# Experts: the list of tokens by place built with one-hot matrices and matmuls, and tile buffers in the output's memory

## The chip, the cores and the metric

The kernel runs on one core of a Trainium2 chip. The metric is the device time of one execution in microseconds. Five engines work beside each other and meet at semaphores: TensorE (PE, with its weight loads shown apart as PEld), VectorE (DVE), ScalarE (ACT), GpSimd (POOL) and SyncE (SP, which here issues DMAs). Each engine works off its own instructions in the order in which they are written.

## The reference

Two layers over 1024 tokens (2 batches of 512) of width 512: a selective state-space layer, a mixture of experts, attention, and a set of gated low-rank adapters. The change is inside the mixture of experts:

```python
def _moe_forward(x, gate_w, w_gate_up, w_down, shared_w_gate_up, shared_w_down):
    x2 = x.reshape(-1, orig_shape[-1])                      # 1024 x 512
    gu_s = x2 @ shared_w_gate_up.T                          # shared expert: 512 inner
    g_s, u_s = jnp.split(gu_s, 2, axis=-1)
    shared_out = jax.nn.silu(g_s) * u_s @ shared_w_down.T
    probs = jax.nn.softmax(x2 @ gate_w.T, axis=-1)          # 16 experts
    topk_vals, topk_idx = jax.lax.top_k(probs, 2)
    topk_vals = topk_vals / jnp.sum(topk_vals, axis=-1, keepdims=True)
    combine = jnp.sum(one_hot(topk_idx, 16) * topk_vals[..., None], axis=1)
    gu = jnp.einsum('th,eih->eti', x2, w_gate_up)           # routed experts: 128 inner
    g, u = jnp.split(gu, 2, axis=-1)
    out_e = jnp.einsum('eti,ehi->eth', jax.nn.silu(g) * u, w_down)
    moe_out = jnp.einsum('eth,te->th', out_e, combine)
    return (moe_out + shared_out).reshape(orig_shape)
```

Each token goes to two of 16 experts, so there are 2048 pairs of a token and an expert. The kernel computes only those pairs.

## The kernel before, in words

`moe_phase` (L1158 to L1577) is one phase of the program; a barrier stands before and after it. It has three parts.

**The shared expert** is treated as four experts of 128 inner columns (`EB` = 4), each over two halves of the tokens: eight units `u` = 0 to 7, each 24 matmuls on PE (L1312 to L1330: 12 into `pg`, the gate, and 12 into `pu`, the up part). Every weight is split into two parts, `gu[0]` (rounded, by ACT, `high`) and `gu[1]` (the rest). The rest of the first expert's `gu` is made by DVE, the rest of experts 1 to 3 by POOL (`low`, L1428 to L1431). Before the first unit of an expert PE waits for that rest (`gul`, L1320). After each unit ACT applies silu, DVE multiplies (`af`, L1551), ACT rounds (`a[0]`, L1409) and DVE makes the rest (`a[1]`, L1556).

**The routing** stands between the units. The pairs are laid out in places: 31 tiles (`NT`) of 128 places, each tile with tokens of one expert only. DVE counts the pairs of each expert (`counts`, after unit 0), computes the place of each pair (`places`, before unit 2, result `at_u`), and the expert of each tile (`owners`, before unit 3, result `owner_u`). Then the list by place, which token stands in a place, is made through DRAM: SP has written zeros to `slot_dram` (L1261), POOL scatters the token numbers with 16 indirect DMAs (L1438; `low(3)` is written after the eighth of them, L1440), SP waits for all of them (L1265), reads the list back (L1266), PE transposes it (L1332) and DVE turns it into integers, `slot_u` (L1560). SP issues its DMAs in program order, so the loads of tiles 3 and later (L1267) stand behind its wait for the scatters.

**The routed tiles.** For each tile POOL gathers 128 token rows (`xg`, L1446, `NX` = 3 buffers), PE transposes them (`turn`), ACT copies them out (`keep_x`), PE multiplies with the tile's expert (`gate_up`), ACT and DVE make the activation, PE turns it (`turn_act`) and multiplies with the down weights (`down`), DVE copies the result (`keep_y`, L1539, `NY` = 3 buffers `yt`) and SP stores it to `y_dram` (L1256). The order on PE is written out by hand (L1339 to L1346): `gate_up(t+1)`, `turn_act(t)`, `turn(t+2)`, `down(t-1)`. SP loads each tile's weights into a ring of `NW` = 7 buffers, of which the first four hold the shared expert's weights at first (`routed`, L1240). Before the first `turn`, PE waits for the list, for the silu and for `af` of all eight units (L1333 to L1335).

At the end PE multiplies the shared expert's activations with its down weights into `f_acc`, the phase's output, and POOL gathers the rows of `y_dram` back by pair (`yg`, L1453), which DVE weighs and adds to `f_acc` (L1576).

Of the kernel before, what the change touches and what calls it, by code (L numbers as in the profile page):

```python
# [36 lines left out]
NW, NX, NY = 7, 3, 3  # L37
# [1120 lines left out]
def moe_phase(nc, w_gu, w_dn, route_par, xn_dram, slot_dram, y_dram, route_dram, xT, ident, f_acc):  # L1158
# [3 lines left out]
    with ExitStack() as ctx:  # L1162
# [11 lines left out]
        par = sb("par", [P, 16 + TT + 32 + P])  # L1174
        io, tok, io32, below = (par[:, i:j] for i, j in ((0, 16), (16, 16 + TT), (16 + TT, 48 + TT), (48 + TT, 48 + TT + P)))
        allone = sb("allone", [P, P])
        none = sb("none", [32, P])
# [10 lines left out]
        at_u = sb("at_u", [P, 2 * TT], U32)  # L1188
        past = sb("past", [P, 32, NR])
        owner = sb("owner", [P, 32])  # L1190
        owner_u = sb("owner_u", [P, 32], U32)
        slots = sb("slots", [32, P])
        slot_u = sb("slot_u", [P, 32], U32)
        xg = sb("xg", [P, NX, DM])
# [5 lines left out]
        yt = sb("yt", [P, NY, DM])  # L1200
        yg = [sgl[:, 0], sgl[:, 1], af[:, 0], af[:, 1]] + [xg[:, i] for i in range(NX)]
# [9 lines left out]
        ld_par, cst, hot, ranked, link, at_done, owner_done, none_st, sent, ld_slot, slot_t, slot_d = (sem(n) for n in (  # L1211
            "ld_par", "cst", "hot", "ranked", "link", "at_done", "owner_done", "none_st", "sent", "ld_slot", "slot_t", "slot_d"))
# [8 lines left out]
        units = [(e, b) for e in range(EB) for b in range(NB)]  # L1221
        pairs = [(i, j) for i in range(TT) for j in range(2)]
# [6 lines left out]
        def _(sp):  # L1229
# [45 lines left out]
        def _(pe):  # L1275
# [58 lines left out]
            pe.wait_ge(sl_d, len(units))  # L1334
            pe.wait_ge(af_d, len(units))  # L1335
# [11 lines left out]
            down(NT - 1)  # L1347
            pe.wait_ge(dnl, EB)
# [10 lines left out]
        def _(act):  # L1359
# [42 lines left out]
            high(0)  # L1402
            high(1)
            for u, (e, b) in enumerate(units):
                act.wait_ge(gp, u + 1)
                act.wait_ge(af_d, max(u - 1, 0))
                act.activation(sgl[:, b, :], pg[:, b, :], ACT.Silu).then_inc(sl_d, 1)
                act.wait_ge(af_d, u + 1)
                act.activation(a[0][:, e, b * L:(b + 1) * L], af[:, b, :], ACT.Copy).then_inc(ah_d, 1)  # L1409
                if b == 1 and e + 2 < EB:  # L1410
                    high(e + 2)
            keep_x(0)
            keep_x(1)
            silu(0)
            for t in range(NT):
# [4 lines left out]
                if t + 2 < NT:  # L1420
                    keep_x(t + 2)
            for i in range(TT):
# [34 lines left out]
        def _(dve):  # L1457
# [9 lines left out]
            dve.memset(none[:], 0.0).then_inc(cst, 1)  # L1467
# [5 lines left out]
            for j in range(2):  # L1473
                dve.tensor_tensor(oh[:, j], io.unsqueeze(1).to_broadcast([P, TT, NR]),
# [21 lines left out]
            def places():  # L1496
# [7 lines left out]
                dve.tensor_copy(at_u[:], at[:].rearrange("p j i -> p (j i)")).then_inc(at_done, 1)  # L1504

            def owners():

                then(dve.tensor_tensor(past[:], io32.unsqueeze(2).to_broadcast([P, 32, NR]),
# [34 lines left out]
            for u, (e, b) in enumerate(units):  # L1543
                if u == 2:
                    places()
                elif u == 3:
                    owners()
# [4 lines left out]
                if u == 0:  # L1552
                    counts()
                dve.wait_ge(ah_d, u + 1)
# [4 lines left out]
            dve.wait_ge(slot_t, 1)  # L1559
            dve.tensor_copy(slot_u[:], px[:, 1, 0:32]).then_inc(slot_d, 1)  # L1560
# [8 lines left out]
            keep_y(NT - 1)  # L1569
            for n, (i, j) in enumerate(pairs):  # L1570
# [876 lines left out]
def build_program(nc, x, w_small, small_bias, a_log, route_par, ident_dram, w_pieces,  # L2447
# [6 lines left out]
    slot_dram = scratch("slot_dram", (32 * P, 1))  # L2454
# [7 lines left out]
    with ExitStack() as ctx:  # L2462
# [13 lines left out]
        moe_phase(nc, w_gu, w_dn, route_par, xn_dram, slot_dram, y_dram, route_dram, xT, ident, x1)  # L2476
# [9 lines left out]
def layouts(d):  # L2486
# [37 lines left out]
    def by_place(w):  # L2524
# [10 lines left out]
        "route_par": np.concatenate([np.tile(np.arange(16), (P, 1)), np.arange(T).reshape(TT, P).T, np.tile(np.arange(32), (P, 1)),  # L2535
# [35 lines left out]
```

## Time and profile before

| | us |
|---|---|
| median of 3 runs (1600.76 to 1602.91) | 1602.06 |
| the profiled execution | 1600.2 |
| its span in the trace | 1598.4 |
| PE busy over the span | 1436.8 (90%) |
| DVE busy | 1144.9 (72%) |
| POOL busy | 797.7 (50%) |
| ACT busy | 654.9 (41%) |
| first matmul of the expert phase, from the span's start | 921.76 |
| last addition of the expert phase starts | 1119.88 |

Times in the trace are counted from the span's start. A row of the timeline gives start, duration, engine, line, operation, output and inputs, the shape, how many instructions the row merges, and in brackets how long the engine stood idle before it and what it was waiting for. In the table by windows "PEclk" is the granted TensorE clock as a share of 2.4 GHz and "DMA share" the mean busy share of the 16 DMA engines. Matmuls overlap in the pipeline, so the distance between two starts tells the pace, not the duration of one.

### The profile page before, as it was taken

What the parts mean: (1) busy time and instruction counts of PE and PEld (TensorE: products, weight loads), DVE (VectorE), ACT (ScalarE), POOL (GpSimd) and SP (SyncE); (2) the same over time, 40 slices, a digit from 0 to 9 for tenths busy, and PEclk for the clock granted to TensorE, in tenths of its full rate; (3) what the DMA queues carried; (4) which work ended last, traced back from release to release, by engine and by line L of the source; (5) the groups of instructions that cost most, each with busy time, mean ns of one, the idle gap of its engine ahead of it and who ended that gap; (6) DMA issues with size and microseconds to landing.
All of it is one profiled execution on the core that took longest, in us unless ns stands there. A gap on an engine that the chain in (4) does not pass through costs nothing. (4 is left out here: it accounts for less than half of the span.)

```text
span 1598.4 us, 25885 instructions
## 1 busy us (share of the span) xinstructions
PE 1436.8 (90%) x8249; PEld 1071.9 (67%) x8249; DVE 1144.9 (72%) x1879; ACT 654.9 (41%) x1230; POOL 797.7 (50%) x657
## 2 busy tenths in 40 slices
PE   4799999999999999999999785998388778999598
PEld 3577877788788877887788574776265433444487
DVE  5797888988978899889888651555688566754132
ACT  4344434433444344333443131552334166757321
POOL 3167566666675766666755634324473222323422
PEclk8899999999999999999999997999599788999799
DMA  5243334323322333333232043996345334431331
GB/s 180 80 135 91 93 111 122 99 89 106 127 86 92 118 113 98 94 103 125 86 106 67 30 137 119 361 395 192 128 149 192 87 101 132 156 114 71 128 109 50
DMA packets 90706, 198.54 MB, mean 124 GB/s; under 512 B 13824, under 2 KB 28032, under 8 KB 90240
## 3 DMA queue, kind: packets, MB, share of 16 engines
q1 hardware_dynamic: 86352, 185.20, 35.9%
q0 software_dynamic: 4272, 12.33, 2.4%
q8 instruction: 41, 0.67, 0.2%
q14 instruction: 41, 0.34, 0.1%
HBM read 167.37 MB, written 34.12 MB: 126 GB/s over the span
## 5 line engine op out<-in xcount | busy, mean ns | idle before, releaser
L925 DVE SCALAR_TENSOR_TENSOR ss_cv<-ss_pp,ss_cpar,ss_cv 128x511 f32<-128x511 f32 (+2 forms) x288 | 214.5, 746 | 28.2 <-ACT ss_cv L775 20.7
L945 DVE TENSOR_TENSOR_SCAN ss_Lm<-ss_daz,ss_id 128x1024 f32<-128x1024 f32 x64 | 194.8, 3043 | 0.4
L73 PE MATMUL ss_pp<-xT,wx 128*128 128x512 f32 x384 | 159.8, 416 | 13.2 <-PEq L62 8.9
L2209 DVE CUSTOM_DVE_ANT_0 at_junk<-at_p,at_mask 128x128 bf16<-128x128 f32 (+3 forms) x256 | 113.4, 483 | 67.8 <-PE at_p L1990 56.3
L74 PE MATMUL ss_pp<-xT,wx 128*128 128x512 f32 x384 | 151.3, 394 | 0.0
L75 PE MATMUL ss_pp<-xT,wx 128*128 128x512 f32 x384 | 150.9, 393 | 0.0
L1093 POOL TENSOR_TENSOR ss_CD<-ss_din,ss_Cc 128x1024 f32<-128x1024 f32 x48 | 121.9, 2541 | 21.6 <-ACT ss_Cc L795 21.6
L1120 POOL TENSOR_TENSOR ss_rstd<-ss_var,ss_half 128x1 f32<-128x1 f32 x64 | 67.4, 1053 | 116.8 <-DVE ss_var L1004 116.2
L2098 ACT ACTIVATE at_PT<-at_p 128x512 f32<-128x512 f32 (+3 forms) x256 | 98.2, 434 | 49.8 <-PE at_p L2009 47.5
L1107 POOL TENSOR_TENSOR ss_z<-ss_zf,ss_z 128x512 fp32r<-128x512 f32 x64 | 102.4, 1601 | 28.6 <-ACT ss_z L841 28.5
L73 PE MATMUL ss_pt<-ss_wo,ss_z 128*128 128x512 f32 x256 | 107.7, 421 | 2.3 <-POOL ss_z L1107 2.3
L775 ACT ACTIVATE ss_cv<-ss_pp,ss_cpar 128x512 f32<-128x512 f32 x96 | 74.0, 771 | 85.6 <-PE ss_pp L75 85.6
L689 PE MATMUL ss_py<-ss_M,ss_xdt 128*64 128x128 f32 x1024 | 101.9, 281 | 2.2 <-DVE ss_var L1004 2.2
L73 PE MATMUL ss_pp<-xT,wg 128*128 128x512 f32 x256 | 102.8, 402 | 0.0
L75 PE MATMUL ss_pt<-ss_wo,ss_z 128*128 128x512 f32 x256 | 101.2, 395 | 0.0
L74 PE MATMUL ss_pt<-ss_wo,ss_z 128*128 128x512 f32 x256 | 101.0, 394 | 0.0
L73 PEld LDWEIGHTS ss_pp<-xT,wx 128*128 128x128 f32 x384 | 72.6, 189 | 42.2 <-issue 18.7
L1990 PE MATMUL at_p<-at_KS,at_QS 96*128 96x128 bf16 (+3 forms) x256 | 81.5, 335 | 21.2 <-DMA at_KS<-k_stack 14.4
L75 PE MATMUL ss_pp<-xT,wg 128*128 128x512 f32 x256 | 100.5, 392 | 0.0
L74 PE MATMUL ss_pp<-xT,wg 128*128 128x512 f32 x256 | 99.9, 390 | 0.0
L689 PEld LDWEIGHTS ss_py<-ss_M,ss_xdt 128*64 128x64 f32 x1024 | 67.2, 136 | 44.4 <-issue 31.1
L835 ACT ACTIVATE ss_ysq<-ss_y 128x512 f32<-128x512 f32 x64 | 40.0, 625 | 113.8 <-PE ss_py L709 78.4
(340 smaller groups left out, 3736.7 us busy)
## 6 DMA issues: line engine op xcount, KB each, us to landing
ss_daz<-daz_dram SPq DMA_DIRECT2D x64, 512.0 KB, 3.7
ss_stage<-w_pieces SPq DMA_DIRECT2D x102, 256.0 KB, 2.7
ss_din<-din_dram SPq DMA_DIRECT2D x48, 512.0 KB, 5.2
mo_raw_gu<-w_gu SPq DMA_DIRECT2D x34, 512.0 KB, 5.3
mo_raw_dn<-w_dn SPq DMA_DIRECT2D x35, 256.0 KB, 7.6
y_dram<-mo_yt SPq DMA_DIRECT2D x31, 256.0 KB, 6.5
at_QS<-q_stack SPq DMA_DIRECT2D x16, 384.0 KB, 4.9
at_KS<-k_stack SPq DMA_DIRECT2D x16, 384.0 KB, 7.8
```

Of the source, the lines that this page charges most:

```text
L73: pe.matmul(out, lhs[0], rhs[0], start=start, stop=False)
L74: pe.matmul(out, lhs[0], rhs[1], start=False, stop=False)
L75: return pe.matmul(out, lhs[1], rhs[0], start=False, stop=stop)
L689: last = pe.matmul(dst, xdt[:, j, h * PH:(h + 1) * PH], M[:, j % 2, h, :], start=True, stop=(j == 0))
L775: act.activation(cv[:, m % 2, :], pp[:, m % 2, :], ACT.Identity, scale=cpar[:, m, KC - 1:KC], bias=cpar[:, m, KC:KC + 1]).then_inc(acc, 1)
L925: dve.scalar_tensor_tensor(cv[:, m % 2, i:], pp[:, m % 2, :L - i], cpar[:, m, KC - 1 - i:KC - i], cv[:, m % 2, i:], ALU.mult, ALU.add).the ...
L945: dve.tensor_tensor_scan(Lm[:, j % 2, :], daz[:, j % 2, :], id8[:].rearrange("p h t -> p (h t)"), 0.0, ALU.mult, ALU.add).then_inc(scan, 1)
L1093: pool.tensor_tensor(CD[:, q], din[:, q], Cc[:, b, j * P:(j + 1) * P].unsqueeze(1).to_broadcast([P, HG, P]), ALU.mult).then_inc(cd_d, 1)
L1107: pool.tensor_tensor(z[1][:, j % 2], zf[:], z[0][:, j % 2].bitcast(F32), ALU.subtract).then_inc(zl_d, 1)
L1990: pe.matmul(p1[:, n % 3, 0:(i + 1) * P], QS[q][0:KB, h, i * P:(i + 1) * P], KS[q][0:KB, h, 0:(i + 1) * P], start=True, stop=True).then_inc ...
L2098: act.activation(PT[:, k % PR, off[j]:off[j] + w], p2[:, n % 3, 0:w], ACT.Exp, scale=HD ** -0.5).then_inc(ex_d, 1)
L2209: dve.tensor_tensor_reduce(junk[:, n % 2, 0:c], p1[:, n % 3, 0:c], mask[:, L - c:L], 1.0, NEG, ALU.add, ALU.max, mx[:, w % 2, i, h:h + 1]) ...
```

## The change

The list by place is made on the chip. DVE splits each pair's place into its tile and its row in the tile (four small instructions at the end of `places`), and makes two one-hot matrices (`inverse`): `in_tile` [128 x 16 x 32], which holds the token's number in the column of its tile, and `in_row` [128 x 16 x 128], which has a one in the column of its row. PE adds 16 products of them into one PSUM tile, 128 rows by 32 tiles, just before unit 4 (`slots`), and DVE turns that into `slot_u` after unit 4. The scatters, the zero fill, the read back and the waits for them are gone. `owners` moves to unit 0, `places` to unit 1, `inverse` stands in unit 2, each now between the unit's `af` and its `a[1]`. POOL's `low(3)` follows `low(2)` directly. SP issues all tiles' loads in one loop after `owner_done`.

The weight ring `NW` grows from 7 to 9, the gather ring `NX` from 3 to 5. `xg`, `yt` and `in_row` lie in `f_acc`, which is written only at the end: `xg` in rows 0 to 4, `yt` in rows 5 to 7, `in_row` in rows 0 to 3. The last gathers use the `rdn` buffers in place of `xg` (8 buffers, before 7). `FIRST` equals the number of units, so the loops over `range(FIRST, len(units))` are empty.

```diff
-NW, NX, NY = 7, 3, 3
+NW, NX, NY = 9, 5, 3
...
-        xg = sb("xg", [P, NX, DM])
+        xg, yt = f_acc[:, 0:NX, :], f_acc[:, NX:NX + NY, :]
+        in_row = f_acc[:, 0:4, :].rearrange("p i (a n) -> p (i a) n", n=P)
...
-        yg = [sgl[:, 0], sgl[:, 1], af[:, 0], af[:, 1]] + [xg[:, i] for i in range(NX)]
+        yg = [sgl[:, 0], sgl[:, 1], af[:, 0], af[:, 1]] + [rdn[i][:, j].bitcast(F32) for i in range(2) for j in range(2)]
...
+        FIRST = len(units)
...
             for e in range(EB):
                 shared(e)
-            sp.wait_ge(cst, 2)
-            sp.dma_start(slot_dram.rearrange("(s p) o -> s (p o)", p=P), none[:]).then_inc(none_st, 16)
             sp.wait_ge(owner_done, 1)
-            for t in range(NW - EB):
-                routed(t)
-            sp.wait_ge(sent, 16 * 2 * TT)
-            sp.dma_start(slots[:], slot_dram.rearrange("(s p) o -> s (p o)", p=P)).then_inc(ld_slot, 16)
-            for t in range(NW - EB, NT):
+            for t in range(NT):
                 routed(t)
                 if t >= NW - 1:
                     keep(t - NW + 1)
...
+            def slots():
+
+                pe.wait_ge(in_tiles, 1)
+                for n in range(2 * TT):
+                    last = pe.matmul(px[:, 1, 0:32], in_row[:, n, :], in_tile[:, n, :], start=n == 0, stop=n == 2 * TT - 1)
+                last.then_inc(slot_p, 1)
...
+                if u == 4:
+                    slots()
...
-            pe.wait_ge(ld_slot, 16)
-            pe.transpose(px[:, 1, 0:32], slots[:], ident[0:32, 0:32]).then_inc(slot_t, 1)
+            for u in range(FIRST):
+                shared(u)
             pe.wait_ge(slot_d, 1)
...
                 act.wait_ge(dp, i + 1)
+                if i >= NX:
+                    act.wait_ge(y_st[i - NX], 16 * len(range(i - NX, NT, NY)))
                 act.activation(f_acc[:, i, :], pd[:, i % 2, :], ACT.Copy).then_inc(f_d, 1)
...
             low(1)
             low(2)
-            pool.wait_ge(at_done, 1)
-            pool.wait_ge(none_st, 16)
-            for n, (i, j) in enumerate(pairs):
-                pool.indirect_dma_start(slot_dram, bass.IndirectOffsetOnAxis(ap=at_u[:, j * TT + i:j * TT + i + 1], axis=0),
-                                        tok[:, i:i + 1], None).then_inc(sent, 16)
-                if n == TT - 1:
-                    low(3)
+            low(3)
             pool.wait_ge(slot_d, 1)
...
-                dve.tensor_copy(at_u[:], at[:].rearrange("p j i -> p (j i)")).then_inc(at_done, 1)
+                flat = at[:].rearrange("p j i -> p (j i)")
+                then(dve.tensor_copy(at_u[:], flat))
+                then(dve.tensor_scalar(tile_u[:], at_u[:], 7, None, ALU.logical_shift_right))
+                then(dve.tensor_copy(tile_of[:], tile_u[:]))
+                then(dve.scalar_tensor_tensor(row_of[:], tile_of[:], -float(P), flat, ALU.mult, ALU.add))
+
+            def inverse():
+
+                every = [P, 2 * TT, 32]
+                then(dve.tensor_tensor(in_tile[:], io[:, 0:32].unsqueeze(1).to_broadcast(every), tile_of[:].unsqueeze(2).to_broadcast(every), ALU.is_equal))
+                for j in range(2):
+                    part = in_tile[:, j * TT:(j + 1) * TT, :]
+                    then(dve.tensor_tensor(part, part, tok.unsqueeze(2).to_broadcast([P, TT, 32]), ALU.mult))
+                every = [P, 2 * TT, P]
+                dve.tensor_tensor(in_row, io.unsqueeze(1).to_broadcast(every), row_of[:].unsqueeze(2).to_broadcast(every), ALU.is_equal).then_inc(in_tiles, 1)
...
-            for u, (e, b) in enumerate(units):
-                if u == 2:
-                    places()
-                elif u == 3:
-                    owners()
+            def shared(u):
+
+                e, b = units[u]
                 dve.wait_ge(up, u + 1)
...
                 dve.tensor_tensor(af[:, b, :], pu[:, b, :], sgl[:, b, :], ALU.mult).then_inc(af_d, 1)
                 if u == 0:
                     counts()
+                    owners()
+                elif u == 1:
+                    places()
+                elif u == 2:
+                    inverse()
                 dve.wait_ge(ah_d, u + 1)
...
-            dve.wait_ge(slot_t, 1)
-            dve.tensor_copy(slot_u[:], px[:, 1, 0:32]).then_inc(slot_d, 1)
+                if u == 4:
+                    dve.wait_ge(slot_p, 1)
+                    dve.tensor_copy(slot_u[:], px[:, 1, 0:32]).then_inc(slot_d, 1)
```

## Rows read from the trace of the kernel before

**Rows 1.** Windows: length; PE, PEld, DVE, ACT, POOL busy; PEclk; DMA share; GB/s.

```profile
963.00:976.00 13.00, 12.67 (x48) 10.01 (x48) 1.67 (x3) 1.83 (x3) 7.66 (x8) 0.88 0.01 0
...
986.40:1000.00 13.60, 11.40 (x46) 9.14 (x47) 2.86 (x8) 4.75 (x12) 3.51 (x4) 0.74 0.53 179
1000.00:1090.00 90.00, 89.08 (x444) 69.44 (x443) 52.01 (x112) 46.11 (x111) 22.97 (x25) 1.00 0.97 365
```

**Rows 2.** Timeline of PE from unit 5's end to the first routed tiles.

```profile
956.44 0.39 PE L75 MATMUL mo_pu<-xT,mo_gu 128*128 128x512 f32 x1
963.00 0.79 PE L73 MATMUL mo_pg<-xT,mo_gu 128*128 128x512 f32 x1 [6.17 <-POOL mo_gu L1430]
...
975.29 0.39 PE L75 MATMUL mo_pu<-xT,mo_gu 128*128 128x512 f32 x1
979.52 0.24 PE L1332 MATMUL mo_px<-ident,mo_slots 32*128 32x32 f32 x1 [3.85 <-DMA mo_slots<-slot_dram]
986.53 1.09 PE L1282 MATMUL mo_px<-ident,mo_xg 128*128 128x128 f32 x4 [6.77 <-DMA mo_xg<-xn_dram,mo_slot_u]
...
995.10 0.27 PE L1302 MATMUL mo_pu<-ident,mo_act_t 128*128 128x128 f32 x1
...
996.54 1.97 PE L1293 MATMUL mo_pg<-mo_raw_gu,mo_xgT 128*128 128x256 f32 x8 [0.73 <-issue]
998.34 0.27 PE L1302 MATMUL mo_pu<-ident,mo_act_t 128*128 128x128 f32 x1
```

**Rows 3.** Timeline of POOL in the shared units and at the first gather.

```profile
937.50 2.40 POOL L1430 TENSOR_TENSOR mo_gu<-mo_raw_gu,mo_gu 128x1024 fp32r<-128x1024 f32 x1 [7.83 <-ACT mo_gu L1371]
...
959.61 0.97 POOL L1438 DMA_INDIRECT slot_dram<-mo_par,mo_at_u  x1 [7.97 <-issue]
960.60 2.35 POOL L1430 TENSOR_TENSOR mo_gu<-mo_raw_gu,mo_gu 128x1024 fp32r<-128x1024 f32 x1
...
980.27 0.98 POOL L1446 DMA_INDIRECT mo_xg<-xn_dram,mo_slot_u  x1 [4.24 <-DVE mo_slot_u L1560]
```

**Rows 4.** Timeline of PE, two tiles of the steady stretch.

```profile
1012.77 1.97 PE L1293 MATMUL mo_pg<-mo_raw_gu,mo_xgT 128*128 128x256 f32 x8
...
1016.01 1.75 PE L1293 MATMUL mo_pg<-mo_raw_gu,mo_xgT 128*128 128x256 f32 x7
```

**Rows 5.** Timeline of ACT in the same stretch.

```profile
1012.07 0.60 ACT L1379 ACTIVATE mo_xgT<-mo_px 128x512 f32<-128x512 f32 x1
```

**Rows 6.** Timeline of PE in the shared units: ranks, and starts of units.

```profile
928.95 0.41 PE L1317 MATMUL mo_px<-mo_prior,mo_allone 128*128 128x144 f32 x2
...
929.34 0.48 PE L73 MATMUL mo_pg<-xT,mo_gu 128*128 128x512 f32 x1
...
940.35 0.39 PE L73 MATMUL mo_pg<-xT,mo_gu 128*128 128x512 f32 x1
...
945.79 0.39 PE L73 MATMUL mo_pg<-xT,mo_gu 128*128 128x512 f32 x1
```

**Rows 7.** Line 331: weight loads; duration ns min/median/max, first and last start.

```profile
L331 PEld LDWEIGHTS sm_pl<-ident,sm_lgT x8: 133/136/138, 41.6 to 42.0; 16*128 16x128 f32 x8
```

**Rows 8.** Timeline of DVE in the shared units.

```profile
937.97 2.48 DVE L1485 TENSOR_TENSOR mo_dn<-mo_raw_dn,mo_dn 128x512 fp32r<-128x512 f32 x1 [0.78 <-ACT mo_dn L1372]
...
941.99 0.17 DVE L1504 CAST mo_at_u<-mo_at 128x16 uint32<-128x16 f32 x1
942.10 0.69 DVE L1551 TENSOR_TENSOR mo_af<-mo_pu,mo_sgl 128x512 f32<-128x512 f32 x1
...
944.10 0.68 DVE L1508 TENSOR_TENSOR mo_past<-mo_par,mo_upto 128x512 f32<-128x512 f32 x1
...
975.72 0.69 DVE L1551 TENSOR_TENSOR mo_af<-mo_pu,mo_sgl 128x512 f32<-128x512 f32 x1 [3.35 <-PE mo_pu L75]
```

**Rows 9.** The page's costliest groups: one slow two-input form of DVE.

```profile
L945 DVE TENSOR_TENSOR_SCAN ss_Lm<-ss_daz,ss_id 128x1024 f32<-128x1024 f32 x64 | 194.8, 3043 | 0.4
```

**Rows 10.** Stores of `yt` to `y_dram`: issue to landing.

```profile
DMA to landing us min/median/max: 2.0/6.5/8.3
```

More of the change, by code:

```diff
@@ L1173, in moe_phase @@
         route_idx, route_wt = route[:, :, 0:2], route[:, :, 2:4]
-        par = sb("par", [P, 16 + TT + 32 + P])
-        io, tok, io32, below = (par[:, i:j] for i, j in ((0, 16), (16, 16 + TT), (16 + TT, 48 + TT), (48 + TT, 48 + TT + P)))
+        par = sb("par", [P, TT + 2 * P])
+        tok, io, below = (par[:, i:j] for i, j in ((0, TT), (TT, TT + P), (TT + P, TT + 2 * P)))
         allone = sb("allone", [P, P])
-        none = sb("none", [32, P])
         oh = sb("oh", [P, 2, TT, NR])
@@ L1188, in moe_phase @@
         at_u = sb("at_u", [P, 2 * TT], U32)
+        tile_u = sb("tile_u", [P, 2 * TT], U32)
+        tile_of = sb("tile_of", [P, 2 * TT])
+        row_of = sb("row_of", [P, 2 * TT])
+        in_tile = sb("in_tile", [P, 2 * TT, 32])
         past = sb("past", [P, 32, NR])
@@ L1210, in moe_phase @@
             "gp", "up", "sl_d", "af_d", "ah_d", "al_d", "guh", "gul", "dnh", "dnl"))
-        ld_par, cst, hot, ranked, link, at_done, owner_done, none_st, sent, ld_slot, slot_t, slot_d = (sem(n) for n in (
-            "ld_par", "cst", "hot", "ranked", "link", "at_done", "owner_done", "none_st", "sent", "ld_slot", "slot_t", "slot_d"))
+        ld_par, cst, hot, ranked, link, in_tiles, owner_done, slot_p, slot_d = (sem(n) for n in (
+            "ld_par", "cst", "hot", "ranked", "link", "in_tiles", "owner_done", "slot_p", "slot_d"))
         got = [sem(f"got{i}") for i in range(NX)]
@@ L1330, in _ @@
                 last.then_inc(up, 1)
-            pe.wait_ge(ld_slot, 16)
-            pe.transpose(px[:, 1, 0:32], slots[:], ident[0:32, 0:32]).then_inc(slot_t, 1)
+            for u in range(FIRST):
+                shared(u)
             pe.wait_ge(slot_d, 1)
-            pe.wait_ge(sl_d, len(units))
-            pe.wait_ge(af_d, len(units))
+            pe.wait_ge(sl_d, FIRST)
+            pe.wait_ge(af_d, FIRST)
             turn(0)
@@ L1347, in _ @@
             down(NT - 1)
+            if FIRST < len(units):
+                pe.wait_ge(act_d, NT)
+                pe.wait_ge(atl_d, NT)
+            for u in range(FIRST, len(units)):
+                shared(u)
             pe.wait_ge(dnl, EB)
@@ L1400, in high_down, with shared @@
                 act.activation(rdn[0][:, t % 2, :], raw_dn[:, n % NW, :], ACT.Copy).then_inc(rdh_d, 1)
-            high(0)
-            high(1)
-            for u, (e, b) in enumerate(units):
+            def shared(u):
+                e, b = units[u]
                 act.wait_ge(gp, u + 1)
@@ L1411, in _ @@
                     high(e + 2)
+            high(0)
+            high(1)
+            for u in range(FIRST):
+                shared(u)
             keep_x(0)
@@ L1421, in _ @@
                     keep_x(t + 2)
+            for u in range(FIRST, len(units)):
+                shared(u)
             for i in range(TT):
                 act.wait_ge(dp, i + 1)
+                if i >= NX:
+                    act.wait_ge(y_st[i - NX], 16 * len(range(i - NX, NT, NY)))
                 act.activation(f_acc[:, i, :], pd[:, i % 2, :], ACT.Copy).then_inc(f_d, 1)
@@ L1542, in _, with shared @@
             low_down(1)
-            for u, (e, b) in enumerate(units):
-                if u == 2:
-                    places()
-                elif u == 3:
-                    owners()
+            def shared(u):
+                e, b = units[u]
                 dve.wait_ge(up, u + 1)
@@ L1558, in _ @@
                     low_down(e + 2)
-            dve.wait_ge(slot_t, 1)
-            dve.tensor_copy(slot_u[:], px[:, 1, 0:32]).then_inc(slot_d, 1)
+                if u == 4:
+                    dve.wait_ge(slot_p, 1)
+                    dve.tensor_copy(slot_u[:], px[:, 1, 0:32]).then_inc(slot_d, 1)
+            for u in range(FIRST):
+                shared(u)
             weigh(0)
@@ L1569, in _ @@
             keep_y(NT - 1)
+            for u in range(FIRST, len(units)):
+                shared(u)
             for n, (i, j) in enumerate(pairs):
```

14 lines of the change are left out of this document (5 added, 9 removed).

## The prediction

> **What bounds the kernel now.** I went from the table by windows to the timelines of PE, POOL, DVE and ACT over the expert phase, and only there, because the diff touches nothing else. In the shared units PE runs its matmuls back to back; a unit takes 945.79 - 940.35 = 5.44 us [rows 6]. It stops twice.
>
> First, unit 6 starts at 963.00 after 6.17 us of waiting for POOL's `gu` rest [rows 2]. That subtraction, `low(3)`, ran at 960.60, directly behind the eighth scatter, and this scatter came only after POOL had stood 7.97 us for nothing that the profile shows [rows 3]: SP and DVE had nothing outstanding for it, so I read it as the queue of POOL's own DMAs being full. The idle time cost speed too. Over units 6 and 7 the granted clock is 0.88 of 2.4 GHz [rows 1], a part of it at the lower level of 1.2, and they take 975.29 - 963.00 + 0.23 (one matmul's pace, 5.44/24) = 12.52 us, 1.64 more than 2 x 5.44.
>
> Second, after unit 7 PE waits for the list: the transpose of the read back list comes at 979.52 after 3.85 us of waiting for that DMA, POOL's first gather starts at 980.27 [rows 3], and the first rows reach PE at 986.53 after 6.77 us more [rows 2]. The ramp behind it is slow: the clock between 986.4 and 1000 is 0.74 [rows 1].
>
> From there a tile takes 1016.01 - 1012.77 = 3.24 us [rows 4]. PE is busy 89.08 of 90 us at full clock, and the DMA engines are busy too, 0.97 [rows 1]. Two things could set this pace, so I looked at what released `gate_up`. ACT's copy of the turned rows ends at 1012.07 + 0.60 = 1012.67 [rows 5] and the next `gate_up` starts at 1012.77: PE waits about 0.2 us per tile for a chain through ACT, not for a weight load. The change leaves this chain as it is.
>
> **The change part by part.** Sums are in the trace's time; the profiled execution took 1600.2 us, 1.8 more than its span, and the median of the runs is 1602.06, another 1.9 more.
>
> *The scatters, the read back and the order on POOL.* `low(3)` now needs only ACT's rounding of the fourth expert, which follows unit 3's `af` (948 at the latest, below); with 2.35 us [rows 3] it ends near 953, far ahead of unit 6. Both PE stalls above and the 1.64 us of low clock go. What is late next is counted below.
>
> *DVE, units 0 to 3.* Instructions of 16 elements take 0.17 us (0.21 with the link to the next), and one of 512 elements with two inputs takes 0.68 [rows 8]: 1.03 ns per element on top of about 0.16. `owners` moved into unit 0 is 1.8 us and ends before unit 1 hands over; the kernel before did the same work in unit 3, and it freed SP at 946; now that is about 934.5. In unit 1 `places` grows by four small instructions, 0.8 us. POOL's `low(2)` runs at this time, and a two-input instruction of DVE that meets it took 2.48 us in place of 0.68 [rows 8]: it ran when POOL's 2.40 us ended [rows 3]. So DVE's two subtractions after `places` end at 941.3 to 942.1, and unit 2's `af`, at 942.10 before, comes no later. Then `inverse`: 0.72 (`in_tile`, 512 elements) + 2 x 0.45 (256 each) + 0.16 + 2048 x 0.00103 = 2.27 (`in_row`), 3.9 us. It ends at 945.9 to 946.7; PE wants it at 945.79, where unit 3 ends. I take a wait of 0.7 us. From below it is 0. From above, if a row of 2048 costs what the scan does per element, 3043/1024 = 2.97 ns [rows 9], `in_row` is 6.1 us and the wait 4.5.
>
> The Trainium skill, SBUF — State Buffer, section Who interferes with whom, says that a VectorE instruction with two SBUF inputs and a GpSimd instruction that reads SBUF shut each other out for a whole instruction; this speaks against putting `places` and `inverse` into these units. The trace agrees (2.48 for 0.68). By the rule the wait is the 0.7; if the two engines ran side by side, DVE would reach unit 2's `af` by 940.5 and the wait would be 0.
>
> *PE, the 16 products (`slots`).* A plain f32 product is two records on PE, as the two rank products show: four records between 928.95 and 929.34, and the matmul behind them lasts 0.48 in place of 0.39, so 0.39 + 0.09 = 0.48 in all [rows 6], 0.12 each. 32 records are 3.8 us on PE's path. From below, eight loads of 128 columns in 0.4 us [rows 7] would make it 32 x 0.05 = 1.6; from above, each record on its own as the single one of 0.24 us [rows 2], 7.7. I stay at 3.8, the nearest shape.
>
> The Trainium skill, TensorE: Matmul & The Clock Gate, section LDWEIGHTS, gives a weight load by its columns over 1.2, 107 ns for 128, however few columns move after it. By that the estimate is 32 x 0.107 = 3.4 us; my row says 3.8.
>
> *Gathers and loads.* The list is read by DVE after unit 4's `af` and `a[1]`, about 957, so five gathers are issued from 957 to 964. PE wants the first rows at 973. Before, issue to use took 986.53 - 980.27 = 6.3 us under the loads of tiles 3 to 6. Cover is 16 us, so the gathers cost nothing; if the 7.97 us stop of POOL came back, still nothing, 957 + 8 + 6.3 = 971. Nine tiles' weights load from 934.5 on, up to the last as soon as `low(3)` frees its buffer; in the kernel before only three tiles were loaded ahead of 978.
>
> *The routed tiles and the end.* Same order on PE, same chain through ACT, same bytes per tile: nothing. At the end POOL's 16 gathers run on with eight buffers for seven: nothing. ACT's wait for `y_st` is for stores that POOL has already waited for.
>
> *Sum.* Unit 4 starts at 945.79 + 0.7 + 3.8 = 950.3. Four units of 5.44 end at 972.05. In the kernel before `af` of unit 7 ended 975.72 + 0.69 [rows 8], 0.89 after PE's unit; with a semaphore 0.94. So `turn(0)` starts at 973.0. From there at full clock: 0.6 (turn) + 0.05 + 0.6 (ACT's copy) + 0.1, then two `gate_up` of 998.34 - 996.54 = 1.80, then 1.44 as from 995.10 to 996.54, then one more 1.80 [rows 2]: 8.2 us to `turn_act(1)`, at 981.2. Before, this stood at 998.34, 11.8 us after the first `turn`. From there on all is alike, so the gain is 17.1 us: span 1581.3, the profiled execution 1583.1, the median 1602.06 - 17.1 = **1585.0**.
>
> **The rivals.**
>
> *A: low clock around the list.* PE now stops about 0.7 us, works through 32 short records, and stops 0.94 us before `turn(0)`. For it: after the stop of 6.17 us the clock was down [rows 1]. Against it: after the 0.73 us stop at 996.54 the next `gate_up` ran at full pace [rows 2]. If it comes, `slots` takes twice 3.8, and the units behind lose the 1.64 of units 6 and 7: 5.4 us. 1590.4.
>
> *B: the DMA engines set the pace of the tiles.* They are 0.97 busy, and the change frees them at the start (nine tiles ahead in place of seven). Then PE could win the 0.2 us per tile back, 28 x 0.2 = 5.6: 1579.4. Against it is the row of ACT, which ends 0.1 us before each `gate_up`.
>
> *C: slower than before.* `yt` keeps three buffers, so a store has three tiles, 9.7 us less the 0.7 of the copy and about 0.3 of issue, 8.7, to land; the slowest now takes 8.3 [rows 10]. Five gathers and nine loads may stand in the queues at once. If stores landed later, `keep_y`, then `down`, would wait, and a tile would take a third of landing plus 1. The gain is gone when a tile takes 3.24 + 17.1/31 = 3.79 us, at landings of 10.4; at 11, a tile of 4.0 and 31 x 0.76 - 17.1 = 6.5 us, 1608.6. Against it: a load and a gather are issued only when a tile frees a buffer, so as many bytes move per tile as before; the rows wait longer in SBUF, not in the queues.
>
> *D: the change doesn't do what it says.* The list is early, but tile 0 still waits for its rows, since POOL's queue stops as it did at the eighth scatter and the five gathers meet the loads. The cover of 16 us would have to be used up and 5 us more: 1590. Against it: the DMA engines moved nothing while PE ran units 6 and 7 (share 0.01 [rows 1]), and POOL has no scatters in its queue.
>
> **How the numbers follow.** The forecast has 0.73, A 0.12, D 0.03, B 0.05, C 0.03, and 0.04 is for what I have not thought of. The forecast's own range: wait 0 and `slots` 1.6 gives 2.9 less, 1582.1; wait 4.5 or `slots` 7.7 (not both) 3.9 more, 1588.9. Taking in A, D and part of B, I say 1580.5 to 1591. About 0.2% (3.2 us) is what a measurement of this kernel can tell from no change; all but C and half of the unknown lie beyond it: faster 0.94, same 0.03, slower 0.03.
>
> **What would show it.** In the changed kernel's timeline of PE: no stop before unit 6; a stop of at most 1 us before the 16 products and 3 to 4.5 us for them; `turn(0)` at 972 to 974; clock 1.00 from there; 3.24 us per tile. POOL: `low(3)` by 953, five gathers from about 957. DVE: `inverse` 3.9 us, `in_row` 2.3. The prediction is wrong if the tiles' pace changes either way, if records of `slots` are more than 0.2 us apart, or if the phase ends less than 11 us earlier than at 1119.88 + 0.75.

## The result and the profile after

The changed kernel takes 1583.24 us (median of 4 runs, 1581.51 to 1586.47) beside 1602.49 for the kernel before (4 runs): a ratio of 0.9882, 95% interval 0.9860 to 0.9904. The forecast was a gain of 17.1 us and a median of 1585.0; the measured gain is 19.25. The same kernel, run once more in a later comparison, gave 1584.52 (6 runs) beside 1599.15 (11 runs), 0.9901 [0.9884, 0.9918], 14.6 us. So the gain is 15 to 19 us by runs, and the trace has to say which part of it is the change.

I compare marks that both traces have, all in us from the start of the span. The expert phase's first matmul stands at 921.76 before and 920.69 after; the second `turn_act` at 998.34 [rows 2] and 982.33. This stretch is thus 76.58 before and 61.64 after: **14.94 less, forecast 17.1**. From there to the last `keep_y` it is 94.56 before and 94.59 after, so the tiles' pace is unchanged. From the last `keep_y` to the last addition of the phase it is 26.98 and 28.49, 1.5 more. The whole span is 18.7 shorter; the rest of that is 1.07 ahead of the phase and 4.2 behind it (477.8 from the end of the last addition to the end of the span, then 473.5), in phases that the change doesn't touch. The last `keep_y` and the last addition, before and after:

```profile
1092.90 0.69 DVE L1539 COPY mo_yt<-mo_pd 128x512 f32<-128x512 f32 x1 [0.46 <-PE mo_pd L75]
1119.88 0.75 DVE L1576 SCALAR_TENSOR_TENSOR x<-mo_sgl,mo_route,x 128x512 f32<-128x512 f32 x1 [0.70 <-DMA mo_sgl<-y_dram,mo_at_u]
```

```profile
1076.92 0.69 DVE L1568 COPY x<-mo_pd 128x512 f32<-128x512 f32 x1 [0.45 <-PE mo_pd L75]
1105.41 0.75 DVE L1614 SCALAR_TENSOR_TENSOR x<-mo_rdn,mo_route,x 128x512 f32<-128x512 f32 x1 [0.64 <-DMA mo_rdn<-y_dram,mo_at_u]
```

The windows of the changed kernel (length; PE, PEld, DVE, ACT, POOL busy; PEclk; DMA share; GB/s):

```profile
945.00:952.00 7.00, 6.78 (x43) 5.79 (x42) 5.22 (x5) 2.10 (x3) 2.37 (x1) 0.85 1.04 410
952.00:973.00 21.00, 21.00 (x91) 17.12 (x89) 4.25 (x7) 4.29 (x7) 4.97 (x5) 0.97 0.38 112
973.00:982.00 9.00, 6.94 (x37) 5.77 (x37) 3.55 (x7) 4.08 (x9) 2.96 (x3) 1.00 0.22 58
982.00:1000.00 18.00, 17.78 (x91) 13.70 (x90) 9.84 (x22) 9.42 (x23) 4.91 (x6) 1.00 0.84 288
1000.00:1070.00 70.00, 69.20 (x345) 54.14 (x346) 40.57 (x86) 35.81 (x85) 16.88 (x18) 1.00 0.95 364
```

PE is busy for the whole of units 5 to 7; both long waits of [rows 2] are gone. The low clock of [rows 1] is gone from the ramp (1.00 for 0.74), but there is a new stretch of it, 0.85, around the 16 products. The last row answers to the steady stretch of [rows 1]: same clock, same load on the DMA engines.

PE's timeline, the phase's first matmul and then from the products to the second `turn_act`:

```profile
920.69 0.76 PE L73 MATMUL mo_pg<-xT,mo_gu 128*128 128x512 f32 x1 [6.36 <-DVE mo_gu L1486]
...
945.95 3.76 PE L1313 MATMUL mo_px<-mo_in_tile,x 128*128 128x32 f32 x32 [0.22 <-DVE x L1533]
949.54 0.48 PE L73 MATMUL mo_pg<-xT,mo_gu 128*128 128x512 f32 x1
949.85 0.56 PE L74 MATMUL mo_pg<-xT,mo_gu 128*128 128x512 f32 x1
950.22 0.63 PE L75 MATMUL mo_pg<-xT,mo_gu 128*128 128x512 f32 x1
950.64 0.63 PE L73 MATMUL mo_pg<-xT,mo_gu 128*128 128x512 f32 x1
...
972.77 0.39 PE L75 MATMUL mo_pu<-xT,mo_gu 128*128 128x512 f32 x1
974.15 1.06 PE L1279 MATMUL mo_px<-ident,x 128*128 128x128 f32 x8 [0.99 <-DVE mo_af L1578]
975.55 3.69 PE L1290 MATMUL mo_pg<-mo_raw_gu,mo_xgT 128*128 128x256 f32 x16 [0.34 <-ACT mo_xgT L1392]
...
980.52 1.97 PE L1290 MATMUL mo_pg<-mo_raw_gu,mo_xgT 128*128 128x256 f32 x8 [0.73 <-issue]
982.33 0.27 PE L1299 MATMUL mo_pu<-ident,mo_act_t 128*128 128x128 f32 x1
```

The 32 records (PE's entries in the trace, two for each product) take 949.54 - 945.95 = 3.59 us, 0.112 each. The matmuls behind them start 0.43 apart and last 0.63, where those of the shared units last 0.39 and start 5.44/24 = 0.227 apart: the clock has fallen to its lower level. `turn(0)` waits for unit 7's `af`, not for rows, and from it to the second `turn_act` it is 8.18 us (11.81 before).

POOL's and DVE's timelines, with the rows that answer to [rows 3] and [rows 8]:

```profile
937.27 2.40 POOL L1452 TENSOR_TENSOR mo_gu<-mo_raw_gu,mo_gu 128x1024 fp32r<-128x1024 f32 x1 [8.60 <-ACT mo_gu L1384]
948.78 2.37 POOL L1452 TENSOR_TENSOR mo_gu<-mo_raw_gu,mo_gu 128x1024 fp32r<-128x1024 f32 x1 [9.11 <-ACT mo_gu L1384]
959.36 1.18 POOL L1462 DMA_INDIRECT x<-xn_dram,mo_slot_u  x1 [8.21 <-DVE mo_slot_u L1593]
```

```profile
937.33 2.37 DVE L1521 TENSOR_SCALAR mo_tile_u<-mo_at_u 128x16 uint32<-128x16 uint32 x1
...
941.37 0.69 DVE L1578 TENSOR_TENSOR mo_af<-mo_pu,mo_sgl 128x512 f32<-128x512 f32 x1
941.97 0.68 DVE L1528 TENSOR_TENSOR mo_in_tile<-mo_par,mo_tile_of 128x512 f32<-128x512 f32 x1
942.68 0.88 DVE L1531 TENSOR_TENSOR mo_in_tile<-mo_in_tile,mo_par 128x256 f32<-128x256 f32 x2
943.60 2.29 DVE L1533 TENSOR_TENSOR x<-mo_par,mo_row_of 128x2048 f32<-128x2048 f32 x1
```

`low(3)` is done at 948.78 + 2.37 = 951.15, 11 us ahead of unit 6 (962.12). `inverse` takes 945.89 - 941.97 = 3.92 us. The first gather leaves POOL 14.8 us ahead of its use. One row was not foreseen: a shift of 16 integers, with a single input (`mo_tile_u`, the first DVE row), took 2.37 us, as long as POOL's `low(2)` beside it.

The stores of `yt`, issue to landing [rows 10], and who waited for them (us in total, times):

```profile
DMA to landing us min/median/max: 2.0/6.0/9.6
...
  POOL mo_sgl L1469: 24.8, 1
  DVE x L1568: 1.1, 1
```

### The profile page after: what moved, and what is told of

The parts are those of the page before. It is cut to its first block and busy times, and to the rows that moved or that the text cites. A ratio compares the mean times of both kernels' runs of the same rounds, so it can differ in the third digit from the quotient of the medians.

```text
span 1579.7 us, 25937 instructions
## 1 busy us (share of the span) xinstructions
PE 1434.6 (91%) x8280; PEld 1071.3 (68%) x8280; DVE 1148.4 (73%) x1885; ACT 655.3 (41%) x1230; POOL 778.6 (49%) x641
## 5 line engine op out<-in xcount | busy, mean ns | idle before, releaser
L945 DVE TENSOR_TENSOR_SCAN ss_Lm<-ss_daz,ss_id 128x1024 f32<-128x1024 f32 x64 | 198.7, 3104 | 0.4
```

Of the source, the lines that this page charges most:

```text
L945: dve.tensor_tensor_scan(Lm[:, j % 2, :], daz[:, j % 2, :], id8[:].rearrange("p h t -> p (h t)"), 0.0, ALU.mult, ALU.add).then_inc(scan, 1)
```

## The experiments

The theory: PE no longer waits for `gu` and the list, which is worth 15 to 17 us; what is missing of the forecast is the price of the 16 products, above all a low clock that they leave behind. The rivals: that the gain is the order of `low(3)` alone, that the larger rings are a part of it, or that the 19 us of the first comparison hold something more.

**Order alone.** The kernel before, with `low(3)` one scatter earlier:

```
-                if n == TT - 1:
+                if n == TT - 2:
```

> The kernel before, with POOL's low(3) written after the seventh scatter in place of the eighth, so that it runs before POOL's long stop. I read the interval from the first matmul of the expert phase to the second turn_act: before 998.34 - 921.76 = 76.6 us, after the change 982.33 - 920.69 = 61.6. Theory (the list ends last, and PE's stop before unit 6 is hidden behind it): the stop of 6.17 us before unit 6 is gone, PE's wait for the list grows by as much, the interval stays 76 to 78, and the time is within 0.2% of before. Rival (the two stops add up, and the order on POOL alone is worth the stop and the 1.64 us of low clock): interval about 69, time 7.8 us less.

Measured: 1598.6 beside 1598.35, ratio 1.0002 [0.9987, 1.0018]. POOL and then PE:

```profile
950.40 0.96 POOL L1438 DMA_INDIRECT slot_dram<-mo_par,mo_at_u  x1 [0.30 <-issue]
951.38 2.41 POOL L1430 TENSOR_TENSOR mo_gu<-mo_raw_gu,mo_gu 128x1024 fp32r<-128x1024 f32 x1
958.92 0.99 POOL L1438 DMA_INDIRECT slot_dram<-mo_par,mo_at_u  x1 [5.12 <-issue]
```

```profile
975.83 0.31 PE L1332 MATMUL mo_px<-ident,mo_slots 32*128 32x32 f32 x1 [8.39 <-DMA mo_slots<-slot_dram]
982.75 1.09 PE L1282 MATMUL mo_px<-ident,mo_xg 128*128 128x128 f32 x4 [6.62 <-DMA mo_xg<-xn_dram,mo_slot_u]
```

The stop before unit 6 is gone, and PE waits 8.39 us for the list in place of 3.85 [rows 2]. The stretch to the second `turn_act` is 72.86, 3.7 less than before, between the two expectations: `low(3)` now runs inside POOL's stop, so that the scatters behind it, and the list, come about 3.7 us earlier. In the times even this can't be seen: the interval leaves room for a gain of 2.1 us at most. The scatters, not the place of `low(3)`, held PE up. The eighth scatter stopped again, 5.12 us behind `low(3)`, at 958.92 where it stood at 959.61 [rows 3], so it doesn't follow the instruction ahead of it. That POOL's queue of DMAs is full there is still only my reading, and no run here tries it. The number of DMAs alone isn't it: the 16 gathers at the end of the kernel before, indirect DMAs of POOL too, start 1.24 to 1.74 us apart without such a stop.

**The buffers alone.** The kernel before with rings of nine and five, the tile buffers in the output's memory, the last gathers in `rdn`, and ACT's wait for `y_st`:

```
-NW, NX, NY = 7, 3, 3
+NW, NX, NY = 9, 5, 3
...
-        xg = sb("xg", [P, NX, DM])
+        xg, yt = f_acc[:, 0:NX, :], f_acc[:, NX:NX + NY, :]
...
-        yt = sb("yt", [P, NY, DM])
-        yg = [sgl[:, 0], sgl[:, 1], af[:, 0], af[:, 1]] + [xg[:, i] for i in range(NX)]
+        yg = [sgl[:, 0], sgl[:, 1], af[:, 0], af[:, 1]] + [rdn[i][:, j].bitcast(F32) for i in range(2) for j in range(2)]
...
+                if i >= NX:
+                    act.wait_ge(y_st[i - NX], 16 * len(range(i - NX, NT, NY)))
```

> The kernel before, with the buffers of the change alone: weight ring 9, gather ring 5, tile buffers in the output's memory, rdn for the last gathers; the list still goes through DRAM. Theory (the buffers are worth nothing, the list is): interval from the first matmul to the second turn_act 75 to 77 us as before (76.6), 3.24 us per tile, time within 0.2% of before. Rival (deeper prefetch is a part of the gain): 3 us or more less. Second question, the end of the phase: from the last keep_y to the last addition it took 26.98 us before and 28.49 after the change; if the buffers of the last gathers cause that, it is about 28.5 here.

Measured: 1599.88 beside 1598.35, ratio 1.0005 [0.9992, 1.0018]; the stretch is 76.53 (76.58 before), the stop before unit 6 6.43. From the last `keep_y` to the last addition it is 28.32, near the 28.5 of the second question; what that shows is weighed below, under the end. And the other way round, the change with the old rings:

```
-NW, NX, NY = 9, 5, 3
+NW, NX, NY = 7, 3, 3
...
-                if i >= NX:
+                if NX <= i < NX + NY:
```

> The changed kernel with the old ring sizes, 7 weight buffers and 3 gather buffers (still in the output's memory). Theory (the buffers are worth nothing): interval from the first matmul to the second turn_act 61 to 63 us as in the changed kernel (61.6), 3.24 us per tile, time as the changed kernel, about 1583 to 1585. Rival (the early list needs the deeper rings): PE waits for rows or weights in the first tiles, interval 64 or more, time 1587 or more.

Measured: 1586.89, ratio 0.9931 [0.9906, 0.9957]; the stretch 61.29, the profiled span 1579.9 (1579.7 with the large rings). In the kernel before, the buffers are worth nothing, in trace and times. In the changed kernel the trace shows nothing for the rings either, but the times leave a few us open: 1586.89 misses the 1583 to 1585 expected and all but reaches the rival's 1587, and the interval lies above the first of the change (0.9860 to 0.9904) and overlaps the second (0.9884 to 0.9918). The medians come from different chips, and the trace is that of the fastest of the four executions (1581.67), so what the others lost isn't shown.

**The change once more**, with nothing altered, to see what of the 19.25 us stays:

> The changed kernel once more, unaltered. Its executions lay between 1581.5 and 1586.5 us, so I want more of them beside the kernel before. Theory (the expert phase is worth about 15 us, 76.6 - 61.6, and what the first comparison showed beyond that, 19.25, lies in other phases and differs from execution to execution): ratio 0.989 to 0.992, 13 to 17 us less; interval from the first matmul to the second turn_act 61 to 62; lower clock in unit 4 again. Rival (the change also helps the phases behind it): 18 to 20 us less again, and the stretch from the last addition to the end of the span, 477.8 before and 473.5 after, is 474 again.

Measured: 1584.52, ratio 0.9901 [0.9884, 0.9918], 14.6 us. The stretch is 61.64 again, to the hundredth, with the low clock at the same place; behind the phase's last addition there are now 477.0 us, as good as the 477.8 of before. Of the 4.2 us that the first trace of the change had won there, 3.5 didn't come back.

**One pass.** The products' inputs in the kernel's rounded 32-bit type, `F32R` (zeros, ones and small integers lose nothing by it), so that each product is one record and not two. `in_row` then lies in the `rdn` buffers, made by two instructions:

```
-        in_tile = sb("in_tile", [P, 2 * TT, 32])
+        in_tile = sb("in_tile", [P, 2 * TT, 32], F32R)
...
-        in_row = f_acc[:, 0:4, :].rearrange("p i (a n) -> p (i a) n", n=P)
...
+        in_row = [r[:].rearrange("p i (a n) -> p (i a) n", n=P) for r in rdn]
```

> The changed kernel with the one-hot matrices written as fp32r, so that each of the 16 products is one record on PE in place of two; in_row lies in the rdn buffers and is made by two instructions of 1024 elements. In the changed kernel the 32 records took 3.6 us and unit 4 behind them ran its first half at the lower clock (7.14 us for 5.44). Theory (the run of narrow products is what lowers the clock, and shorter means less): products 1.9 us, unit 4 5.4 to 6.3, interval 61.6 less 2 to 3.4. Rival (the clock falls for another reason, such as the stop of 0.2 us ahead of them): products 1.9, unit 4 still 7.1, interval 61.6 less 1.5 to 1.9. If records cost the same per product whatever their number, products stay 3.6.

Measured: 1578.1 (4 runs), ratio 0.9876 [0.9851, 0.9902]; the stretch is 58.54, 3.1 less than in the change. PE:

```profile
946.51 1.96 PE L1313 MATMUL mo_px<-mo_in_tile,mo_rdn 128*128 128x32 f32 x16 [0.28 <-DVE mo_rdn L1534]
948.32 0.48 PE L73 MATMUL mo_pg<-xT,mo_gu 128*128 128x512 f32 x1
...
949.10 0.39 PE L73 MATMUL mo_pg<-xT,mo_gu 128*128 128x512 f32 x1
```

16 records take 1.81 us, 0.113 each, so the price is that of the record. PE also stopped 0.28 us for DVE, as in the change, and the clock stayed at its upper level: unit 4 takes 5.55 us.

**Spread.** The change, with two products behind each step of unit 4 in place of 16 in a row:

```
-                if u == 4:
-                    slots()
...
+                    if u == 4:
+                        slots(2 * k)
```

> The changed kernel with the same 32 records, but two of the 16 products after each group of three matmuls of unit 4 in place of all before it. Theory (a run of narrow products with nothing between is what lowers the clock): no lower clock in units 4 and 5, records cost what they did (3.6 us in all), interval 61.6 less 1.7, about 59.9. Rival (the stop of 0.2 us or the time at which the clock is looked at sets the drop): the drop is there as before, interval 61.6. Other rival: going to and fro between wide and narrow matmuls costs more than 0.12 us each, unit 4 longer than 5.44 + 3.8.

Measured: 1582.47 (4 runs), ratio 0.9886 [0.9865, 0.9907]. The stretch is 58.58, less than the 59.9 expected; 1.1 us of its 3.1 less than the change lie in units 0 to 3, ahead of the products.

```profile
948.56 0.53 PE L1314 MATMUL mo_px<-mo_in_tile,x 128*128 128x32 f32 x4
948.92 0.48 PE L73 MATMUL mo_pg<-xT,mo_gu 128*128 128x512 f32 x1
```

Unit 4 takes 956.90 - 947.88 = 9.02 us = 5.44 + 32 x 0.112: the same 32 records, no wait for DVE, no matmul behind them at 0.63, and a granted clock of 1.00 throughout.

**Both.** One pass, and spread:

> The changed kernel with both edits that shortened the way to the first tile: the 16 products in one pass (32-bit rounded inputs, one record each) and two of them behind each step of unit 4. Theory: what the products cost is their records' time on PE, and the low clock behind them comes only when many stand in a row. Then the 16 records of about 0.12 us add 1.9 us to unit 4 (5.44 + 1.9 = 7.3), PE doesn't stop ahead of them, the clock stays at its upper level through units 4 to 7, and from the first matmul to the second turn_act it is 58.5 or a little less, as with the products in one pass or spread alone: the two edits save the same microseconds twice. Time within 0.2% of that of one pass alone (ratio to before about 0.987). Rival: each edit saves its own part, 1.7 us for the clock and 1.6 to 1.9 for the records; then the interval is 56.9 and the ratio 0.986 or under.

Measured: 1578.03 (4 runs), ratio 0.9868 [0.9848, 0.9889].

```profile
945.84 0.29 PE L1314 MATMUL mo_px<-mo_in_tile,mo_rdn 128*128 128x32 f32 x2
945.98 0.47 PE L73 MATMUL mo_pg<-xT,mo_gu 128*128 128x512 f32 x1
```

The stretch is 57.0, by which the rival (56.9) seems right. But 1.14 us of the 1.54 to one pass alone were won ahead of the products, in units 0 to 3 (23.72 us from the first matmul to unit 3's last, against 24.86); behind unit 3 the two differ by 0.4 (table below), the wait for DVE. So the two edits do save the same clock twice, and the expectation erred in comparing a stretch that holds unit 0's chance.

**Twice.** The change with the 32 records run a second time over the first result:

```
+                for n in range(2 * TT):
+                    last = pe.matmul(px[:, 1, 0:32], in_row[:, n, :], in_tile[:, n, :], start=n == 0, stop=n == 2 * TT - 1)
```

> The changed kernel with the 16 products made twice, the second time over the first result. It tells the price of one record and what the clock does behind a longer run of narrow products. Theory (the records' time is the price, and the low clock comes from the narrow products, not from the stop of DVE ahead of them): 64 records of 0.112 to 0.12 us take 7.2 to 7.7 us at the upper clock; the clock falls while they still run, so that the later ones are slower, up to 0.23 us each, and the whole takes 9 to 11 us; unit 4 behind them starts at the lower level and takes 7 us or more. From the first matmul to the second turn_act 67 to 70 us (61.64 before). Rival (the low clock is chance, or comes from the stop): the records stay at 0.112, 7.2 us, and unit 4 loses no more than the 1.7 us that it loses now: 65.2 us.

Measured: 1596.07 (7 runs) beside 1599.82, ratio 0.9971 [0.9960, 0.9982]; the stretch is 69.12, in the theory's 67 to 70. (That is 7.5 more than the change; the phases behind took 481.4 us here, 4.4 more than in the change's repetition.) PE, and two windows of it:

```profile
946.32 4.55 PE L1313 MATMUL mo_px<-mo_in_tile,x 128*128 128x32 f32 x32 [0.23 <-DVE x L1535]
950.68 7.01 PE L1315 MATMUL mo_px<-mo_in_tile,x 128*128 128x32 f32 x32
957.51 0.77 PE L73 MATMUL mo_pg<-xT,mo_gu 128*128 128x512 f32 x1
```

```profile
946.00:949.40 3.40, 3.17 (x28) 3.08 (x27) 2.16 (x4) 1.90 (x3) 0.24 (x1) 0.95 1.04 418
950.70:957.50 6.80, 6.80 (x33) 6.80 (x34) 1.36 (x1) 0.00 (x0) 0.81 (x1) 0.50 0.88 336
```

PE is busy all through the second window and its granted clock is 0.50, the lower level: it falls while the products run, and it stays down without any stop of PE.

**Later.** The products ahead of unit 6 in place of unit 4, and the list read behind unit 6:

```
-                if u == 4:
+                if u == 6:
                     slots()
...
-                if u == 4:
+                if u == 6:
                     dve.wait_ge(slot_p, 1)
```

> The changed kernel with the 16 products before unit 6 in place of unit 4, and the list read after unit 6. It tries the cover that I gave the gathers. Theory: the list comes at about 970, the first gather is issued at 970.4 and its rows land about 3.4 us later, when PE wants them (974.2); interval 61.6 plus 0 to 1.5. Rival (the gathers need the 6 us or more that they took in the kernel before): interval plus 3 or more. The lower clock, if the narrow products cause it, moves to unit 6.

Measured: 1582.49 (2 runs), ratio 0.9888 [0.9863, 0.9913]; the stretch 61.78.

```profile
957.39 3.65 PE L1313 MATMUL mo_px<-mo_in_tile,x 128*128 128x32 f32 x32
...
961.90 0.63 PE L73 MATMUL mo_pg<-xT,mo_gu 128*128 128x512 f32 x1
...
974.64 0.63 PE L1279 MATMUL mo_px<-ident,x 128*128 128x128 f32 x4 [0.99 <-DVE mo_af L1578]
975.96 0.66 PE L1279 MATMUL mo_px<-ident,x 128*128 128x128 f32 x4 [0.69 <-DMA x<-xn_dram,mo_slot_u]
```

PE didn't wait ahead of the products here at all, and still the matmuls of unit 6 behind them fell to 0.63: the stop isn't the cause. The first gather left at 970.74, 3.9 us ahead of its use, and PE waits just 0.69 for the second tile's rows: of the 14.8 us by which the change is early, about 11 are spare.

**Unit 7 behind the tiles.** One pass, and the routed tiles start one shared unit earlier; the last gathers use `raw_dn` where they used `sgl` and `af`:

```
-        yg = [sgl[:, 0], sgl[:, 1], af[:, 0], af[:, 1]] + [rdn[i][:, j].bitcast(F32) for i in range(2) for j in range(2)]
+        yg = [raw_dn[:, i, :] for i in range(4)] + [rdn[i][:, j].bitcast(F32) for i in range(2) for j in range(2)]
...
-        FIRST = len(units)
+        FIRST = len(units) - 1
```

> The one-record list (as e3_one_pass, whose interval is 58.5) with the last shared unit moved behind the routed tiles (FIRST is one less), and the last gathers in rdn and raw_dn buffers, since sgl and af are then in use. Theory: the end of the phase is set by POOL's gathers (16 at about 1.4 us), PE has room there; the tiles start 5.44 us earlier, the interval is 53.1, the stretch from the last keep_y to the last addition grows from 28.0 to 30 or 31; 2 to 3.5 us less than e3_one_pass, about 16 to 20 less than before on the same chip. Rival (PE is the bound at the end): the stretch grows by the whole 5.44, no gain.

Measured: 1579.37 (5 runs), ratio 0.9866 [0.9848, 0.9884]. The stretch is 54.34, 4.2 less than one pass in place, but from the last `keep_y` (1070.00) to the last addition it is 32.67, 4.7 more, so that nothing is won. POOL, ACT and DVE at the end:

```profile
1093.67 0.94 POOL L1469 DMA_INDIRECT mo_rdn<-y_dram,mo_at_u  x1 [0.30 <-issue]
1101.26 0.60 ACT L1446 ACTIVATE x<-mo_pd 128x512 f32<-128x512 f32 x1 [2.12 <-PE mo_pd L75]
1101.88 1.54 DVE L1615 SCALAR_TENSOR_TENSOR x<-mo_rdn,mo_route,x 128x512 f32<-128x512 f32 x2 [1.18 <-ACT x L1446]
```

The last row holds the last two additions, the second from 1102.67. They wait for ACT, ACT waits for PE, and POOL's last gather left more than 8 us before. So PE sets the end, as the rival had it, and not POOL's gathers. The run also brought a case of its own for the clock:

```profile
946.27 2.20 PE L1313 MATMUL mo_px<-mo_in_tile,mo_rdn 128*128 128x32 f32 x16 [1.25 <-DVE mo_rdn L1534]
948.31 0.77 PE L73 MATMUL mo_pg<-xT,mo_gu 128*128 128x512 f32 x1
948.88 0.63 PE L74 MATMUL mo_pg<-xT,mo_gu 128*128 128x512 f32 x1
```

With a stop of 1.25 us ahead of them, 16 records (2.04 us here) were enough for the clock to fall.

All of these by one measure that unit 0 doesn't enter: from the start of unit 3's last matmul to that of unit 7's last, where four units alone are 21.76 us. "PE waits" is the gap to the next start less a matmul's pace of 0.227; "products" is the time of their records; "lost behind" is what the units behind the products (in "before", behind the wait) take beyond their own matmuls at the upper level.

```
kernel          unit 3 to 7   over 21.76   PE waits   products   lost behind
before             29.73         7.97        6.33       none        1.64
order alone        21.76         0           0          none        0
the change         27.43         5.67        0.38       3.59        1.70
 once more         27.45         5.69        0.37       3.60        1.72
 old rings         27.47         5.71        0.38       3.68        1.64
later (unit 6)     26.99         5.23        0          3.49        1.7
one pass           24.13         2.37        0.44       1.81        0.1
spread             25.48         3.72        0          3.58        0.1
both               23.72         1.96        0          1.79        0.2
twice              35.92        14.16        0.38      11.19        2.6
```

## Why the prediction was right, and where it was off

The two waits and the low clock at unit 6 went as forecast, and nothing of them came back: the change itself is worth 14.9 us up to the second `turn_act`. The forecast of that stretch was 59.4 (981.2 - 921.76) and it took 61.64, 2.2 more. By its steps:

- **Wait ahead of the products: 0.7, measured 0.38.** The collision of DVE and POOL came as described, though it struck the shift and not the subtractions; unit 2's `af` was at 941.37, no later than before [rows 8], and `inverse` took the 3.9 us.
- **The products: 3.8, measured 3.59** (0.12 and 0.112 per record). The Trainium skill, TensorE: Matmul & The Clock Gate, section LDWEIGHTS, gave an estimate of 3.4; "one pass" and "twice" bear out that the price goes by the record.
- **The four units behind: 21.76, measured 23.46. This is the step that failed.** I had put the low clock into rival A, with a chance of 0.12, and argued against it from the 0.73 us stop of [rows 2], which had cost nothing. I looked for stops; it was the products. One of A's two parts came about: the products themselves ran at the upper clock, without the 3.8 that A had added, but unit 4 behind them lost 1.70, nearly the 1.64 that A had taken from units 6 and 7.
- **From unit 7's last matmul to `turn(0)`: 0.94, measured 1.15. The ramp: 8.2, measured 8.18. `turn(0)`: 973.0, measured 974.15.**
- **What was taken as given: units 0 to 3.** Their last matmul starts 23.80 us behind the first one before and 24.65 after, 0.85 more. In unit 0 PE starts at the lower clock after a wait of about 6 us, and from 6 to all 12 of the first half's matmuls run at the lower level: it differs from trace to trace (23.5 to 24.9 over all of them) and follows none of the edits, so I take it for a chance of each execution.
- **The tiles: 3.24, measured 1012.99 - 1009.74 = 3.25 [rows 4].** Rival B fell: the DMA engines are a little less busy (0.95) and nothing is faster. Rival C came close: the slowest store landed after 9.6 us, above my limit of 8.7, and `keep_y` waited once, 1.1 us; in the repetition it waited three times, 3.5 us in all, at a slowest landing of 9.9. The pace didn't show it: from the second `turn_act` to the last `keep_y` it is 94.59 and 94.60.
- **The end: nothing, measured 1.5 more.** The last 16 gathers of POOL start 1.406 us apart, 1.335 before. The cause stays open. "The buffers alone" has 1.403 and 28.32, which speaks for the new buffers of the last gathers; "order alone", with the old ones, has 1.408 and 27.85, which speaks against them. The nine traces with eight buffers and unit 7 in place have 27.98 to 28.71, all above the two with the old buffers (26.98 and 27.85), so a part of the 1.5 may be the change's.
- **The list early, against rival D: right**, with some 11 us to spare.

Adding up: 1.07 + 14.94 - 1.51 + 4.2 = 18.7 of the span. That the median came within 1.8 us of the forecast is luck: what was won outside the stretch outweighed the 2.2 missing in it and the 1.5 lost at the end; the repetition, where most of that was missing, gained 14.6.

## What to carry to other kernels

Where a list is scattered through DRAM and read back, one-hot matrices can turn it around in a few microseconds of DVE and PE, provided that both have a gap or are not on the path; here it took POOL's scatters out of the path, and in the traces the buffers had no part in the gain. Narrow matmuls put in a row between wide ones are priced by the record, and after them the wide ones must be read for their clock; in one pass, and mixed in among the wide ones, they cost a third (1.96 us for 5.67) and leave the clock up. That version, 1578.03 and a ratio of 0.9868 [0.9848, 0.9889], has the lowest median of all, but its interval and those of the change, 0.9882 [0.9860, 0.9904] and 0.9901 [0.9884, 0.9918], overlap, so that its advantage over the change is shown by the traces and not by the times.

## What the runs showed of the hardware

- PE's clock falls behind narrow products even where PE is never idle. It fell after 3.6 us of records of 32 columns in all four traces that have them in a row, one of these with no stop ahead of them, and inside the run of 64; after 16 of them it stayed up with a stop of 0.28 us ahead (1.81 us of records), and fell with one of 1.25 (2.04 us), in one trace each. Mixed in, two or four records behind every three matmuls of 512 columns, it stayed at 1.00 both times. Where between these the turn lies was not tried, nor whether it is the 32 columns or that nearly all the numbers in these matrices are zeros.
- A DVE instruction of 16 integers with a single input stood for 2.37 us while POOL's subtraction of 2.40 ran; a cast of 16 elements, alone, takes 0.17 [rows 8]. In all nine traces that have the shift it takes 2.36 to 2.38. The Trainium skill, SBUF — State Buffer, section Who interferes with whom, has the form `tensor_scalar` among those that can take the pair of ports shared with GpSimd; the trace agrees, and shows that an instruction of 16 elements can be held up for the whole of POOL's.
- The phases behind the expert phase, alike in all the kernels, took 473.4 to 481.4 us over the twelve traces, and 473.5 and 477.0 in two of one and the same kernel, while the stretch in question was 61.64 in both. Whether the moment at which the phase ends has a part in this stays open: the three traces with the scatters have 477.8 to 479.5, but "unit 7 behind the tiles" and "twice" have 477.9 and 481.4. For a change of 1% the marks of its own phase tell more than the times.
